# Transposes of the coming group, and the three gate steps behind them, one block later in a hand-written order

## The chip, the cores and the metric

The kernel runs on one core of one Trainium2 chip. The metric is the device time of one execution in microseconds (us). The median of three runs of the kernel before is 592.28 us (591.86 to 592.6).

## The reference, cut to what matters

An image batch of 32 samples is cut into 36 patches of 768 values each, projected to 256 values and normalised; a class token and 77 text tokens are added, so a sample is T = 114 tokens of D = 256. Then come two residual layers: a causal linear attention, and a softmax attention whose four projections are a mixture of experts.

```python
h = h + attn(layernorm(h))        # linear attention, 16 heads of 16
h = h + ffn(layernorm(h))         # softmax attention with mixture projections

# inside ffn, per sample:
pooled = x.mean(axis=1)
logits = relu(pooled @ gw1.T + gb1) @ gw2.T + gb2
top_vals, top_idx = top_k(logits, 2)
gates = softmax(top_vals)
# each of q, k, v, o:
main   = x @ Wm.T
xv     = (x @ V[idx].T) * S[idx]
expert = sum over the two experts of gate * (xv @ U[idx].T)
out    = main + expert + b
```

The gate of a sample must be known before its expert part can be scaled; the main part and the product with V need only x.

## The kernel before, in words

The samples go in eight groups of four (G = 4). The linear layer of the groups is numbered g = 0 to 7, the mixture layer g = 8 to 15. A turn i (0 to 15) attends with group i, prepares group i+1 (its q, k, v) and begins group i+2 (normalising, transposing, its gate). Each turn has four blocks, one for each sample s = 0 to 3.

The order of the work on every engine is written out by hand: a table names, for each engine's queue, the steps of one turn, as (step, group relative to i, part). Turn 0 has its own table, turns 1 to 5 use LINEAR_ORDER, turns 6 to 13 MIXTURE_ORDER (lines 163 to 193), turns 14 and 15 two more. The function run (line 503) calls the steps in that order; each step waits on semaphores that other engines raise. Steps of the linear layer alone and of the mixture layer alone are left out where they don't apply.

The steps that the tables and the prediction name:

- LN (lines 938 and 1242): statistics on VectorE, then the reciprocal deviation and shift on GpSimd. LNX (868): ScalarE writes the normalised x into xn.
- XT (544, 810, 990): eight TensorE transposes of xn into two psA banks; ScalarE copies each bank to xnT; VectorE subtracts to get xnT_low and, for a mixture group, sums over tokens into pooled.
- G part 0 (634, 844): the product of pooled with gw1, and a relu on ScalarE. Part 1 (640, 1002, 849, 1263): the logits on TensorE, the top two on VectorE, an exponential on ScalarE and a chain of nine small GpSimd instructions that ends in gwide. Part 2 (645, 1007): a transpose of gwide on TensorE, and four VectorE products that write cT.
- XV parts 0 to 2 (651, 1013): the products with V for q, k and v; VectorE scales each by cT into xvs. QK and V (554, 574): the projections of the next group, which read xvs.
- M, MT, MX (620, 628, 971, 983): scores without softmax, their row maxima (mtop, then two small steps that write mrow) on VectorE, a transpose of mrow on TensorE, and the spread of it (mwide) on VectorE, which S (604) reads. KM and QM (1257, 1260): GpSimd splits k and q by head parity. SX: the exponential. AV, TN, TC: context, normalisation and its transposes. OV, OM: the output projection. HB (1283): GpSimd adds the output bias to hid.

Two psA banks are used in turn by QK, V, XT, G, XV, MT and OV, in the order of TensorE's table; a step that takes a bank waits until the step that had it two uses ago has been emptied (fill, line 519). So the table also sets whom a step waits for:

```python
def fill(bank, event_, g, n):
    if bank in occupant:
        ev, was, m = occupant[bank]
        ev.wait(pe, was, m)
    occupant[bank] = (event_, g, n)
```

GpSimd's table for these turns is QM, QM, KM, KM, G part 1, LN(3), HB(1); in turn 13 there is no group i+3, so LN falls away there.

Of the kernel before, what the change touches and what calls it, by code (L numbers as in the profile page):

```python
# [26 lines left out]
G = 4  # L27
# [63 lines left out]
def blocks_of(g):  # L91
# [71 lines left out]
MIXTURE_ORDER = dict(  # L163
    pe=(
# [8 lines left out]
    ),  # L173
    act=(
# [4 lines left out]
    ),  # L179
    dve=(  # L180
# [1352 lines left out]
```

## Time and profile before

| what | value |
|---|---|
| median of three runs | 592.28 us |
| the profiled execution, its own time | 592.84 us |
| its span, first to last instruction | 589.9 us |
| TensorE matmul busy | 558.9 us (95%) |
| VectorE busy | 421.5 us (71%) |
| ScalarE busy | 257.7 us (44%) |
| GpSimd busy | 243.0 us (41%) |
| mean granted TensorE clock | 0.990 of full speed |

The time of an execution is that of the whole launch; the span is what lies between the first and the last instruction in the trace. Busy times add up all instructions of an engine; matmul ends are modelled, so a busy TensorE need not be at its peak. In the rows further down PE is TensorE (PEld its weight loads), DVE VectorE, ACT ScalarE, POOL GpSimd; a row of the timeline gives start, length, engine, line, operation, output and inputs, and in brackets the idle time ahead of it and what ended that.

### The profile page before, as it was taken

The numbers are of one execution on the slowest core, as the hardware profiler recorded it, in microseconds if no ns is written. First come the engines' busy times: TensorE is split into PE (matmuls) and PEld (weight loads), VectorE is DVE, ScalarE is ACT, GpSimd is POOL, SyncE is SP. The second block draws the span as 40 slices with busy tenths as digits, with TensorE's granted clock in tenths as the row PEclk, the third lists the DMA queues.
The fourth block names the chain that finished last, engine by engine and source line by source line (L and its number), as shares of the span: only waits on it lengthen the run. The fifth ranks groups of instructions, "written<-read, shape, count | busy, mean of one in ns | idle before, by whom it ended". The sixth has DMA issues, their size and how long they took to land.

```text
span 589.9 us, 14579 instructions
## 1 busy us (share of the span) xinstructions
PE 558.9 (95%) x6022; PEld 441.0 (75%) x6022; DVE 421.5 (71%) x1045; ACT 257.7 (44%) x511; POOL 243.0 (41%) x278
## 2 busy tenths in 40 slices
PE   6789999999999999999999999999999999999797
PEld 2567777888877878776677787787887877787576
DVE  7768899898887788666567576485576676674764
ACT  2354446265463553413544435435345444425242
POOL 6375437143270534354544543433525335417000
PEclk9889999999999999999999999999999999999999
DMA  8340622000000000000000001000010010010012
GB/s 307 109 157 2 188 105 74 1 11 11 1 11 2 1 2 1 2 1 2 2 2 1 3 1 33 2 30 5 2 34 1 2 33 1 1 33 2 2 34 64
DMA packets 10605, 18.81 MB, mean 32 GB/s; under 512 B 1902, under 2 KB 7966, under 8 KB 10541
## 3 DMA queue, kind: packets, MB, share of 16 engines
q1 hardware_dynamic: 9819, 17.80, 9.0%
q8 instruction: 48, 0.79, 0.5%
q0 software_dynamic: 672, 0.05, 0.2%
q14 instruction: 16, 0.13, 0.1%
q10 hardware_dynamic: 50, 0.04, 0.0%
HBM read 12.94 MB, written 3.74 MB: 28 GB/s over the span
## 4 chain that ended last, share of the span: by engine, by line
PE 83%; DVE 11%; ACT 3%; DMA 1%; issue 1%; SPq 0%; POOL 0%; DVEq 0%; ACTq 0%
PE psA L540 38%; PE psS L597 14%; PE psO L540 9%; PE psO L676 9%; PE psN L687 5%; DVE mtop L974 4%; PE psN L697 2%; PE psS L615 2%; PE psA L550 2%; PE psA L631 1%; DVE mrow L980 1%; DMA hid<-z 1%; DVE probs L966 1%; DVE stat L946 1%; DMA wraw<-in_w_proj 1%
## 5 line engine op out<-in xcount | busy, mean ns | idle before, releaser
L1253 POOL TENSOR_SCALAR q_half<-q_full,parity 128x456 f32<-128x456 f32 x62 | 90.2, 1465 | 101.2 <-ACT q_full L821 86.0
L974 DVE TENSOR_REDUCE mtop<-psS 114x8 f32<-114x912 f32 x64 | 67.9, 1102 | 9.5 <-PE psS L597 9.4
L966 DVE TENSOR_TENSOR probs<-psS,mask 114x912 f32<-114x912 f32 x64 | 67.7, 1101 | 7.7 <-PE psS L597 7.7
L597 PE MATMUL psS<-q_half,k_full 32*114 32x228 f32 x1024 | 64.0, 361 | 1.1 <-DVE probs L966 0.7
L841 ACT ACTIVATE probs<-psS 114x912 f32<-114x912 f32 x64 | 56.1, 930 | 20.4 <-PE psS L597 20.4
L676 PE MATMUL psO<-probs,v_ext 114*32 114x114 f32 x2048 | 63.2, 264 | 0.0
L1253 POOL TENSOR_SCALAR k_half<-k_full,parity 128x456 f32<-128x456 f32 x32 | 45.2, 1423 | 39.6 <-ACT k_full L821 39.6
L676 PEld LDWEIGHTS psO<-probs,v_ext 114*32 114x32 f32 x2048 | 47.5, 109 | 13.1 <-issue 6.9
L855 ACT ACTIVATE avT<-psO 128x456 f32<-128x456 f32 x64 | 35.3, 552 | 49.6 <-PE psO L676 48.2
L1245 POOL TENSOR_TENSOR rstd<-ve,nhalf 114x4 f32<-114x4 f32 x16 | 16.7, 1045 | 96.7 <-DVE mneg L953 67.1
L597 PEld LDWEIGHTS psS<-q_half,k_full 32*114 32x114 f32 x1024 | 45.8, 172 | 7.9 <-issue 4.1
L832 ACT ACTIVATE v_ext<-psA 114x512 f32<-114x512 f32 x32 | 19.1, 597 | 57.9 <-PE psA L540 57.9
L1031 DVE RECIPROCAL rden<-psN 114x16 f32<-114x16 f32 x32 | 8.2, 255 | 45.2 <-PE psN L687 45.2
L687 PE MATMUL psN<-ident,avT 128*114 128x128 f32 x256 | 38.9, 274 | 1.5 <-ACT avT L855 1.5
L865 ACT ACTIVATE ctx_high<-psN,cols 128x114 fp32r<-128x114 f32 x64 | 19.2, 353 | 43.2 <-PE psN L697 43.0
L687 PEld LDWEIGHTS psN<-ident,avT 128*114 128x114 f32 x256 | 29.8, 134 | 9.1 <-issue 6.3
L872 ACT ACTIVATE xn<-hid,shiftn,rstd 114x256 f32<-114x256 f32 x62 | 32.1, 592 | 4.6 <-POOL shiftn L1247 4.6
L597 PE MATMUL psS<-k_half,q_full 32*114 32x228 f32 x512 | 33.3, 373 | 0.4
L540 PE MATMUL psO<-lw_o,ctxT 128*114 128x256 f32 x128 | 32.9, 380 | 0.0
L985 DVE TENSOR_TENSOR mwide<-psA,minus_slot 128x456 fp32r<-128x456 f32 x32 | 20.2, 632 | 16.0 <-PE psA L631 15.9
L1033 DVE TENSOR_TENSOR ctxt<-psN,rden 114x256 f32<-114x256 f32 x64 | 27.2, 425 | 2.2
L827 ACT ACTIVATE expo<-psA 128x456 f32<-128x456 f32 x32 | 17.6, 550 | 21.2 <-PE psA L540 21.2
(258 smaller groups left out, 1392.8 us busy)
## 6 DMA issues: line engine op xcount, KB each, us to landing
xin<-in_xin SPq DMA_DIRECT2D x9, 896.0 KB, 5.9
out<-hid SPq DMA_DIRECT2D x7, 308.0 KB
hid<-z SPq DMA_DIRECT2D x9, 128.0 KB, 2.7
out<-hid SPq DMA_DIRECT2D x7, 144.0 KB
wraw<-in_w_proj SPq DMA_DIRECT2D x2, 384.0 KB, 3.6
rows<-in_rows SPq DMA_DIRECT2D x1, 512.0 KB, 5.9
gath<-in_coeff,idx POOLq DMA_INDIRECT x20, 3.6
out<-hid SPq DMA_DIRECT2D x4, 77.0 KB
```

The source lines that it names most:

```text
L540: mm = nc.tensor.matmul(ps, lhsT, rhs, start=first and n == 0, stop=last and n == len(products) - 1, skip_group_check=shared)
L597: mm = nc.tensor.matmul(psS[0:T, r, 2 * cc * T:2 * (cc + 1) * T].rearrange("p (a t) -> p a t", a=2), full[stays][g % 2][rows, cc, cols], h ...
L676: mm = nc.tensor.matmul(psO[VW * (h % 4):VW * (h % 4 + 1), (h // 4) * T:(h // 4 + 1) * T], v_ext[g % 2][:, s, h], probs[s % 2][:, r * SLOT ...
L687: mm = nc.tensor.transpose(psN[0:T, n * 128:(n + 1) * 128], avT[:, n], ident[:])
L841: nc.scalar.activation(of_pair(probs[s % 2], p), pair(p), ACT.Exp).then_inc(probs_ready.of(g).sem, 1)
L855: nc.scalar.activation(avT[:].rearrange("p g t -> p (g t)"), psO[:, 0:GT], ACT.Copy).then_inc(avT_ready.sem, 1)
L872: nc.scalar.activation(xn[:, s], hid[:, sample(g, s)], ACT.Identity, bias=shiftn[:, s:s + 1], scale=rstd[:, s:s + 1]).then_inc(xn_ready.se ...
L966: nc.vector.tensor_tensor(of_pair(probs[s % 2], p), pair(p), mask[:].unsqueeze(1).unsqueeze(1).broadcast_to([T, 2, SLOTS, T]), ALU.mult).t ...
L974: nc.vector.tensor_reduce(mtop[s][:, 2 * p:2 * p + 2], pair(p), AX.X, ALU.max).then_inc(max_done.sem, 1)
L985: nc.vector.tensor_tensor(mwide[s][:], ring("MT", g, s, 0)[:, 0:T].unsqueeze(1).broadcast_to([128, SLOTS, T]), minus_slot[:].unsqueeze(2). ...
L1033: nc.vector.tensor_tensor(ctxt[:], ps[:, :, 0:HD], rden[:].unsqueeze(2).broadcast_to([T, HEADS, HD]), ALU.mult).then_inc(ctx_ready.sem, 1)
L1253: ins = nc.gpsimd.tensor_scalar(half[tensor][g % 2][:, cc, par], full[tensor][g % 2][:, cc], parity[:, par:par + 1], None, ALU.mult)
```

## The change

Three of the four queues of MIXTURE_ORDER are reordered; GpSimd's stays. XT of group i+2 goes from the end of block 1 to the end of block 2 on TensorE, ScalarE and VectorE. Gate part 0 goes from block 2 to block 3 (behind V part 0). Gate part 1 goes, in block 3, from ahead of V part 0 to behind M(1,0) on TensorE and VectorE, and on ScalarE from between the two V parts to behind the second. Gate part 2 goes, in block 4, from ahead of XV part 0 to behind it on TensorE. Nothing is added or removed.

```diff
@@ -163,26 +163,26 @@
 MIXTURE_ORDER = dict(
     pe=(
         ("AV", 0, 0), ("S", 0, 1), ("OV", -1), ("QK", 1, 0), ("TN", 0, 0), ("OUT", -1, 3), ("M", 0, 2),
-        ("OM", -1, 0), ("QK", 1, 1), ("MT", 0, 2), ("TC", 0, 0), ("XT", 2),
-        ("AV", 0, 1), ("S", 0, 2), ("QK", 1, 2), ("G", 2, 0), ("TN", 0, 1), ("OUT", 0, 0), ("M", 0, 3),
-        ("OM", -1, 1), ("QK", 1, 3), ("MT", 0, 3), ("TC", 0, 1),
-        ("AV", 0, 2), ("S", 0, 3), ("G", 2, 1), ("V", 1, 0), ("TN", 0, 2), ("OUT", 0, 1), ("M", 1, 0),
-        ("OM", -1, 2), ("V", 1, 1), ("MT", 1, 0), ("TC", 0, 2),
-        ("AV", 0, 3), ("S", 1, 0), ("G", 2, 2), ("XV", 2, 0), ("TN", 0, 3), ("OUT", 0, 2), ("M", 1, 1),
+        ("OM", -1, 0), ("QK", 1, 1), ("MT", 0, 2), ("TC", 0, 0),
+        ("AV", 0, 1), ("S", 0, 2), ("QK", 1, 2), ("TN", 0, 1), ("OUT", 0, 0), ("M", 0, 3),
+        ("OM", -1, 1), ("QK", 1, 3), ("MT", 0, 3), ("TC", 0, 1), ("XT", 2),
+        ("AV", 0, 2), ("S", 0, 3), ("V", 1, 0), ("G", 2, 0), ("TN", 0, 2), ("OUT", 0, 1), ("M", 1, 0),
+        ("G", 2, 1), ("OM", -1, 2), ("V", 1, 1), ("MT", 1, 0), ("TC", 0, 2),
+        ("AV", 0, 3), ("S", 1, 0), ("XV", 2, 0), ("G", 2, 2), ("TN", 0, 3), ("OUT", 0, 2), ("M", 1, 1),
         ("OM", -1, 3), ("XV", 2, 1), ("XV", 2, 2), ("MT", 1, 1), ("TC", 0, 3),
     ),
     act=(
-        ("AV", 0, 0), ("SX", 0, 1), ("QK", 1, 0), ("LNX", 2), ("QK", 1, 1), ("TC", 0, 0), ("XT", 2),
-        ("AV", 0, 1), ("SX", 0, 2), ("QK", 1, 2), ("G", 2, 0), ("QK", 1, 3), ("TC", 0, 1),
-        ("AV", 0, 2), ("SX", 0, 3), ("V", 1, 0), ("G", 2, 1), ("V", 1, 1), ("TC", 0, 2),
+        ("AV", 0, 0), ("SX", 0, 1), ("QK", 1, 0), ("LNX", 2), ("QK", 1, 1), ("TC", 0, 0),
+        ("AV", 0, 1), ("SX", 0, 2), ("QK", 1, 2), ("QK", 1, 3), ("TC", 0, 1), ("XT", 2),
+        ("AV", 0, 2), ("SX", 0, 3), ("V", 1, 0), ("G", 2, 0), ("V", 1, 1), ("G", 2, 1), ("TC", 0, 2),
         ("AV", 0, 3), ("SX", 1, 0), ("TC", 0, 3),
     ),
     dve=(
         ("SX", 0, 1), ("OV", -1), ("TN", 0, 0), ("OUT", -1, 3), ("M", 0, 2), ("QK", 1, 0), ("OM", -1, 0),
-        ("QK", 1, 1), ("MX", 0, 2), ("TC", 0, 0), ("XT", 2),
+        ("QK", 1, 1), ("MX", 0, 2), ("TC", 0, 0),
         ("SX", 0, 2), ("TN", 0, 1), ("OUT", 0, 0), ("M", 0, 3), ("QK", 1, 2), ("OM", -1, 1), ("QK", 1, 3), ("MX", 0, 3),
-        ("TC", 0, 1),
-        ("SX", 0, 3), ("G", 2, 1), ("TN", 0, 2), ("OUT", 0, 1), ("M", 1, 0), ("OM", -1, 2), ("MX", 1, 0),
+        ("TC", 0, 1), ("XT", 2),
+        ("SX", 0, 3), ("TN", 0, 2), ("OUT", 0, 1), ("M", 1, 0), ("G", 2, 1), ("OM", -1, 2), ("MX", 1, 0),
         ("TC", 0, 2), ("LN", 3),
         ("SX", 1, 0), ("G", 2, 2), ("XV", 2, 0), ("TN", 0, 3), ("OUT", 0, 2), ("M", 1, 1), ("OM", -1, 3),
         ("XV", 2, 1), ("MX", 1, 1), ("XV", 2, 2), ("TC", 0, 3),
```

## Rows read from the trace of the kernel before

**Rows 1.** Head of the profile page.
```profile
span 589.9 us, 14579 instructions
```

**Rows 2.** Busy time by stretch: turn 11 and turn 13 (span, then busy of each engine, clock, DMA).
```profile
396.60:437.35 40.75, 40.25 (x441) 32.02 (x440) 27.00 (x70) 18.25 (x34) 17.41 (x20) 1.00 0.04 13
...
478.10:520.00 41.90, 40.10 (x439) 31.86 (x439) 27.32 (x59) 18.36 (x34) 16.19 (x18) 1.00 0.04 11
```

**Rows 3.** Timeline of turn 11 (start, us, what), ends of blocks 1 and 2.
```profile
406.87 0.64 ACT L821 ACTIVATE q_full<-psA,bias_qs 128x456 f32<-128x456 f32 x1 [2.07 <-PE psA L540]
...
407.57 1.00 PE L550 MATMUL psA<-ident,xn 114*128 114x114 f32 x8 [0.44 <-ACT q_full L821]
...
418.04 0.64 ACT L821 ACTIVATE k_full<-psA,cols 128x456 f32<-128x456 f32 x1 [4.36 <-PE psA L540]
...
418.23 0.99 PE L676 MATMUL psO<-probs,v_ext 114*32 114x114 f32 x32
```

**Rows 4.** Timeline of turn 11, block 4.
```profile
431.56 0.60 DVE L1010 TENSOR_SCALAR cT<-psA,cols 128x4 f32<-128x4 f32 x4
...
431.57 0.60 PE L687 MATMUL psN<-ident,avT 128*114 128x128 f32 x4
...
436.23 0.62 DVE L1017 TENSOR_TENSOR xvs<-psA,cT 128x456 f32<-128x456 f32 x1
...
436.90 0.14 PEld L631 LDWEIGHTS psA<-ident,mrow 114*128 114x128 f32 x1 [0.30 <-DVE xvs L1017]
```

**Rows 5.** Timeline of turn 13, end of block 3.
```profile
508.23 2.35 POOL L1286 TENSOR_TENSOR hid<-hid,rows 114x1024 f32<-114x1024 f32 x1
...
508.33 2.28 DVE L980 TENSOR_TENSOR mrow<-mtop,mrow 114x16 f32<-114x16 f32 x1
...
510.76 0.29 PE L631 MATMUL psA<-ident,mrow 114*128 114x114 f32 x1 [1.31 <-DVE mrow L980]
```

**Rows 6.** Timeline of turn 11, end of block 3.
```profile
426.79 0.17 DVE L980 TENSOR_TENSOR mrow<-mtop,mrow 114x16 f32<-114x16 f32 x1
...
427.53 0.14 PEld L631 LDWEIGHTS psA<-ident,mrow 114*128 114x128 f32 x1
```

**Rows 7.** Timeline of turn 11, block 3: the gate's steps on VectorE, ScalarE, GpSimd.
```profile
420.55 0.16 DVE L1004 MAX8 top<-psA 4x8 f32<-4x8 f32 x1 [0.77 <-PE psA L643]
...
420.83 0.15 DVE L1006 FIND_INDEX8 topi<-top,psA 4x8 uint32<-4x8 f32 x1
...
423.02 0.60 ACT L832 ACTIVATE v_ext<-psA 114x512 f32<-114x512 f32 x1 [0.83 <-PE psA L540]
...
423.51 0.18 ACT L851 ACTIVATE gexp<-gdiff 4x1 f32<-4x1 f32 x1
...
423.86 0.22 POOL L1274 TENSOR_SCALAR gden<-gexp 4x1 f32<-4x1 f32 x1 [1.87 <-ACT gexp L851]
...
426.33 0.28 POOL L1281 COPY gwide<-gates 4x128 f32<-4x128 f32 x1
...
427.95 0.60 ACT L832 ACTIVATE v_ext<-psA 114x512 f32<-114x512 f32 x1 [4.25 <-PE psA L540]
```

**Rows 8.** Timeline of turn 8, end of block 3.
```profile
305.54 0.18 DVE L980 TENSOR_TENSOR mrow<-mtop,mrow 114x16 f32<-114x16 f32 x1
...
305.86 0.29 PE L631 MATMUL psA<-ident,mrow 114*128 114x114 f32 x1 [0.26 <-DVE mrow L980]
```

**Rows 9.** Chain that ended last, in order of time, turn 11: gate step 1.
```profile
420.39 0.13 PE psA L643 x2
```

**Rows 10.** Timeline of turn 13, block 4: gate step 2.
```profile
512.97 0.13 PEld L648 LDWEIGHTS psA<-ident,gwide 4*128 4x128 f32 x1
...
513.47 0.61 DVE L1010 TENSOR_SCALAR cT<-psA,cols 128x4 f32<-128x4 f32 x4 [0.97 <-PE psA L648]
```

**Rows 11.** Timeline of turn 11, block 4: HB and the subtraction behind it.
```profile
433.06 2.39 POOL L1286 TENSOR_TENSOR hid<-hid,rows 114x1024 f32<-114x1024 f32 x1
...
435.80 0.18 DVE L980 TENSOR_TENSOR mrow<-mtop,mrow 114x16 f32<-114x16 f32 x1
```

## The prediction

> **What bounds the kernel now.** I read the page's header first [rows 1], then busy time by stretch, one stretch for each turn of the loop that uses the edited table (turns 6 to 13; a turn works on group i, in four blocks, one a sample). TensorE is busy 40.25 of the 40.75 us of a settled turn [rows 2]; turns 9 to 12 are alike, and turn 13 takes 41.90. So the time of these turns is the sum of TensorE's work plus the few places where its queue stands still, and none of that work is added or removed. The question is only which waits go and which come.
>
> The timeline of turn 11 (396.60 to 437.35) shows two places. First, at the end of block 1 the transposes of x (XT) wait 0.44 us for ScalarE to empty the bank of the product just before, QK(1,1) [rows 3]. Second, in block 4 VectorE works without a gap from the layer-norm statistics through the gate's scaling cT, the scaled xvs, the maxima M(1,1) and the second xvs, which ends at 436.85; the transpose MT(1,1), behind it on TensorE, loads its weights at 436.90, 0.30 us after its weight queue ran dry [rows 4]. There VectorE, not TensorE, sets the next step, with no slack: what delays cT delays the turn.
>
> Turn 13 has a third place. VectorE's small subtraction for mrow lasts 2.28 us where it normally lasts 0.17; it ends at 510.61, just after GpSimd's HB addition (508.23 to 510.58), and MT(1,0) stands 1.31 us on TensorE [rows 5, 6]. This happens in this turn alone, because no layer norm is left for GpSimd to do between the gate and HB.
>
> **The change, part by part.** *XT moved to the end of block 2.* The same eight transposes go with their two ScalarE copies and four VectorE steps. The wait does not go: in block 2 the bank is that of QK(1,3), whose emptying runs from 418.04 to 418.68 while the next TensorE work could begin at 418.23; XT would start some 0.06 after the end, as in block 1, 0.5 us of standing [rows 3]. In block 1 the distance is the same, so 0 gained in turns 7 to 13. VectorE's four steps leave block 1, where nobody waited for them, and fall beside block 3's first products. No DMA and no SyncE or GpSimd entry is moved by the table.
>
> *Gate step 0* moves from block 2 to block 3, same products: 0. On ScalarE its relu follows the emptying of V(1,0), which starts at 423.02 [rows 7], and step 1 asks for it only behind M(1,0): no wait.
>
> *Gate step 1* (logits, top two) moves behind M(1,0) on TensorE and on VectorE. On VectorE it is now queued behind the maxima: its max and index steps took from 420.55 to 420.98, 0.43 us [rows 7], and behind them wait OM(-1,2) and, through the bank's turn, MT(1,0). In turns 9 to 12 the subtraction ends at 426.96 and MT loads at 427.53 [rows 6]: 0.35 us later for the top two (the two overlap by 0.09) is still in time, so 0. In turn 8 (and 7) no OM stands between; MT already waits 0.26 for the subtraction [rows 8], so it will wait 0.35 more, less the 0.13 that step 1 took on TensorE ahead of M [rows 9]: +0.2 each.
>
> *The gate's chain* then ends later. ScalarE does the exponential after emptying V(1,1) now, not V(1,0). From the start of that emptying: 0.49 to the exponential (423.02 to 423.51), 0.18 for it, 0.17 to GpSimd, 2.75 for GpSimd's chain (423.86 to 426.61), 3.59 in all [rows 7]. V(1,1) is emptied from 427.95, so the gate will be there at 431.54 instead of 426.61.
>
> *Gate step 2* now stands behind XV(2,0), where today the transposes TN begin at 431.57 [rows 4]. Gate and TensorE arrive together; what hid 4.9 us is gone. From the load of the gate's transpose to cT took 0.50 us in turn 13, where nothing else delayed it [rows 10]. A load at 431.55 gives cT at 432.05, against 431.56 today: 0.5 late. As that VectorE stretch is contiguous, xvs and MT(1,1) come 0.5 late too. The lower bound is 0.1 (the gate is hidden, and only ScalarE's extra 0.18 us ahead of the context copy moves the statistics); the upper 0.8, since GpSimd's spans and the step to TensorE are not known to 0.3. I take 0.5, nearest to the measured row. Turns 9 to 12: 4 x 0.5 = +2.0. Turn 8: 0.5 + 0.2 = +0.7. Turn 7, where xvs waits for TensorE today and part of the lateness is absorbed: +0.5. Turn 6, without M and MT, only has step 2 on TensorE's own path: +0.2. These last two are estimates (0 to 0.9 and 0 to 0.5).
>
> *HB in turn 13.* GpSimd takes HB up after the gate's chain, so it moves from 508.23 to about 513.2, away from the subtraction at 508.33 and before the next one. By the coincidence of ends in [rows 5] that stall of 1.31 goes; the late cT gives 0.5 back: -0.8. The Trainium skill, SBUF — State Buffer, section Who interferes with whom, states that a VectorE instruction with two SBUF inputs and a GpSimd instruction that reads SBUF exclude each other for the whole instruction; the subtraction has two such inputs. By that rule the stall goes wherever HB goes. Taken as slowness of that subtraction itself, it would stay, and the sum would be 1.3 higher.
>
> **Sum:** 0.2 + 0.5 + 0.7 + 2.0 - 0.8 = +2.6 us. The profiled execution took 592.84 (span 589.9 [rows 1] and 2.9 around it), 0.56 above the median 592.28; it becomes 595.4, and the median 594.9.
>
> **Rivals.** *The gate stays hidden* (not slower). Place: step 2 of block 4. If the gate's copy reaches TensorE while XV(2,0)'s last product still runs, cT follows the statistics as now and only 0.1 is lost. The point is about 0.3 us: the chain must end by 431.25 or so, not 431.54. Then turns 6 to 13 give 0 + 0.1 + 0.3 + 4 x 0.1 - 1.2 = -0.4: 591.9 to 592.3, no change. For it: 0.3 us is within what I know of GpSimd's spans; against it: four links of the chain are measured, and all lie behind V(1,1).
>
> *HB meets another subtraction* (slower by more). HB runs 433.06 to 435.45 in turn 11, and block 4's subtraction starts at 435.80, only 0.35 later [rows 11]. HB follows the layer norm's two steps on GpSimd, and those now stand directly behind a gate chain that ends 4.9 us later. If HB slid more than 0.35 us further than VectorE's chain does, the subtraction would wait for its end; by turn 13's row up to 1.3 a turn, but with a small overrun some 0.3: 5 x 0.3 = +1.5, 596.4. Against it: VectorE's chain hangs on the same gate and slides by 0.5, while the layer norm's end moves by 0.1, so the margin should grow. The skill's section named above makes this the place to look for harm from the change; the trace shows no such collision in block 4 today.
>
> *The turn-13 stall stays* where it is: +3.9, 596.2. Against it: the ends coincide to 0.03 us.
>
> *XT finds its bank empty.* If block 2 let XT run without waiting, 8 x 0.44 = 3.5 at most would come back. With all of that and the gate hidden the time would be near 588.5; with the gate late 591.4. Against it: [rows 3].
>
> **How the numbers follow.** A measurement of this kernel tells about 0.2%, 1.2 us, from no change. My forecast with its bounds (slower by 1.2 to 5) has 0.60; the gate hidden 0.20, nearly all within 0.2%; HB in the way 0.06 and the stall staying 0.05, both slower; XT without a wait 0.09, most of it faster. That gives slower 0.71, same 0.21, faster 0.08. The range runs from the hidden gate to the upper bounds (4 x 0.8 with 0.9, 0.9 and 0.3 for turns 8, 7 and 6, less 0.5 in turn 13, near +4.8): 592.0 to 597.0, which leaves XT's case and the far tail out.
>
> **What the profile after would show.** Right: XT's wait of about 0.4 us at the end of block 2, now for k_full; in turns 9 to 12 VectorE idle between the statistics and cT, waiting for the gate's transpose; MT(1,1) waiting on xvs some 0.5 us; a settled turn of about 41.2 us instead of 40.75; in turn 13 the subtraction at 0.17 us and no wait of MT(1,0). Wrong: settled turns still at 40.8 (the gate was hidden), or XT without a wait, or a subtraction of more than 0.2 us in block 4.

## The result, and the profile after

The kernel after takes 595.45 us (median of 5 runs, 594.97 to 595.9); before, beside it on the same chip, 592.6 (591.86 to 592.75). The ratio is 1.0051, with a 95% interval of 1.004 to 1.0063: slower, by 2.85 us where 2.6 was forecast. The profiled execution of after took 595.9 us, with a span of 592.7 (592.84 and 589.9 before).

First the page's head, then busy time by stretch for turns 11 and 13 (span, then PE, PEld, DVE, ACT, POOL, clock, DMA), as [rows 1, 2].

```profile
span 592.7 us, 14579 instructions
...
399.80:440.94 41.14, 40.59 (x440) 31.90 (x439) 27.03 (x70) 18.22 (x34) 17.48 (x20) 1.00 0.04 13
482.06:523.20 41.14, 40.59 (x441) 31.89 (x440) 25.09 (x60) 18.23 (x34) 16.25 (x18) 1.00 0.04 13
```

Turn 13 is now as long as turn 11. One trap: TensorE's busy time rose with the turn, 40.25 to 40.59, though its work is the same. The products are drawn overlapping (those of XV(2,0) start every 0.21 and last 0.37), so a delay behind one of them falls first into its drawn end, and the loss hardly shows as idle time. From here on a turn's length is taken from the start of its first AV(0,0) product to that of the next; so counted, turn 11 of before is 40.79, and turn 13 is 42.15 in place of the 41.90 of [rows 2], whose stretch ends 0.26 ahead of the next AV. All lengths in us, from the timelines:

| turn | before | after | e1 | e2 | e3 | e4 | e5 | e6 | e7 | e8 | e9 |
|---|---|---|---|---|---|---|---|---|---|---|---|
| 6 | 28.48 | 29.12 | 29.41 | 29.12 | 28.47 | 28.48 | 29.21 | 29.12 | 29.20 | 28.39 | 28.03 |
| 7 | 36.81 | 37.48 | 37.52 | 37.53 | 37.00 | 36.28 | 37.02 | 36.68 | 37.78 | 36.61 | 36.20 |
| 8 | 38.31 | 38.94 | 38.95 | 38.95 | 38.30 | 38.50 | 38.80 | 39.17 | 39.66 | 38.66 | 38.12 |
| 9 to 12, mean | 40.77 | 41.13 | 41.13 | 41.13 | 40.76 | 40.64 | 41.13 | 41.12 | 41.41 | 40.52 | 39.94 |
| 13 | 42.15 | 41.14 | 41.12 | 41.14 | 40.63 | 40.63 | 42.61 | 41.14 | 41.42 | 40.52 | 39.90 |
| sum 6 to 13 | 308.84 | 311.20 | 311.52 | 311.25 | 307.42 | 306.45 | 312.14 | 310.59 | 313.69 | 306.25 | 302.02 |

Turns 6 to 13 lose 2.36 us: +0.64, +0.67, +0.63, four times +0.36, and -1.01. The span's other 0.4 or so lies outside the change: turn 6 starts 0.58 later (212.00, not 211.42), the stretch behind turn 13 is about 0.1 shorter. That start differs between profiled executions, from 210.76 (e6) to 213.12 (e9), though the tables of the earlier turns are the same in all of them; so differences of a microsecond or two between single spans say little, and the turns are what to compare.

Within turn 11 the blocks, by the starts of their AV, were 11.94, 9.73, 9.91 and 9.21 us and are 10.50, 10.69, 10.38 and 9.57. Blocks 1 to 3 together are as before (31.58, now 31.57): what left blocks 1 and 2 stands in 2 and 3. All of the 0.36 is lost in block 4.

Timeline of turn 11 after, ends of blocks 1 and 2, as [rows 3]:

```profile
410.11 0.64 ACT L821 ACTIVATE q_full<-psA,bias_qs 128x456 f32<-128x456 f32 x1 [2.07 <-PE psA L540]
410.30 0.99 PE L676 MATMUL psO<-probs,v_ext 114*32 114x114 f32 x32
...
419.37 0.64 ACT L821 ACTIVATE k_full<-psA,cols 128x456 f32<-128x456 f32 x1 [4.03 <-PE psA L540]
...
420.06 1.00 PE L550 MATMUL psA<-ident,xn 114*128 114x114 f32 x8 [0.44 <-ACT k_full L821]
```

At the end of block 1 TensorE goes on to AV without a wait. At the end of block 2 XT waits the same 0.44 us, for k_full in place of q_full.

Timeline of turn 11 after, block 4 (from 431.37), as [rows 4, 11], with the gate's last step on GpSimd and its transpose:

```profile
434.50 0.28 POOL L1281 COPY gwide<-gates 4x128 f32<-4x128 f32 x1
...
434.60 0.36 PE L540 MATMUL psA<-xnT,vT_q_upper 128*128 128x456 f32 x1
...
434.89 0.13 PEld L648 LDWEIGHTS psA<-ident,gwide 4*128 4x128 f32 x1 [0.31 <-issue]
...
435.05 0.65 PE L687 MATMUL psN<-ident,avT 128*114 128x128 f32 x4
...
435.15 0.61 DVE L1010 TENSOR_SCALAR cT<-psA,cols 128x4 f32<-128x4 f32 x4 [0.19 <-PE psA L648]
...
436.36 2.40 POOL L1286 TENSOR_TENSOR hid<-hid,rows 114x1024 f32<-114x1024 f32 x1
...
439.39 0.17 DVE L980 TENSOR_TENSOR mrow<-mtop,mrow 114x16 f32<-114x16 f32 x1
...
439.82 0.62 DVE L1017 TENSOR_TENSOR xvs<-psA,cT 128x456 f32<-128x456 f32 x1
...
440.50 0.14 PEld L631 LDWEIGHTS psA<-ident,mrow 114*128 114x128 f32 x1 [0.49 <-DVE xvs L1017]
```

Counted from the block's start: cT begins at 3.78 (3.42 before), the last xvs at 8.45 (8.09), and MT(1,1) loads at 9.13 (8.76). The lateness of cT goes through VectorE's stretch undiminished. Who makes cT late can't be read here, since the gate ends (434.78) 0.11 us before its transpose loads: both the gate and XV(2,0), which stands ahead of that transpose, could be what it waits for. HB ends at 438.76, 0.63 us ahead of the subtraction: no collision in this turn.

Timeline of turn 13 after, as [rows 5]:

```profile
512.14 0.17 DVE L980 TENSOR_TENSOR mrow<-mtop,mrow 114x16 f32<-114x16 f32 x1
...
513.24 0.26 PE L631 MATMUL psA<-ident,mrow 114*128 114x114 f32 x1
...
517.11 2.36 POOL L1286 TENSOR_TENSOR hid<-hid,rows 114x1024 f32<-114x1024 f32 x1
```

HB has moved behind the late gate, the subtraction takes 0.17 us, and MT(1,0) waits for nothing.

### The profile page after: what moved, and what is told of

The parts are those of the page before. It is cut to its first block, busy times and chain, and to the rows that moved or that the text cites. A ratio compares the mean times of both kernels' runs of the same rounds, so it can differ in the third digit from the quotient of the medians.

```text
span 592.7 us, 14579 instructions
## 1 busy us (share of the span) xinstructions
PE 561.3 (95%) x6022; PEld 439.9 (74%) x6022; DVE 419.1 (71%) x1045; ACT 257.3 (43%) x511; POOL 243.5 (41%) x278
## 4 chain that ended last, share of the span: by engine, by line
PE 79%; DVE 15%; ACT 2%; DMA 2%; issue 1%; SPq 0%; POOL 0%; DVEq 0%
PE psA L540 36%; PE psS L597 13%; PE psO L676 9%; PE psO L540 8%; DVE mtop L974 5%; PE psN L687 4%; PE psN L697 2%; PE psS L615 2%; PE psA L550 2%; DVE xvs L1017 2%; DVE probs L966 1%; PE psA L631 1%; DVE cT L1010 1%; DMA wraw<-in_w_proj 1%; DMA hid<-z 1%
## 5 line engine op out<-in xcount | busy, mean ns | idle before, releaser
L1270 POOL CAST topf<-topi 4x2 f32<-4x2 uint32 x8 | 1.4, 174 | 61.3 <-DVE topi L1006 61.3
```

## The experiments

All ratios are to the kernel before, on the same chip. Diffs show the entries of MIXTURE_ORDER that move.

**e1_gate_alone.** The kernel before with only the gate's steps at their new places; XT stays at the end of block 1.

```diff
 pe:   -("QK", 1, 2), ("G", 2, 0), ("TN", 0, 1)     +("V", 1, 0), ("G", 2, 0), ("TN", 0, 2)
       -("S", 0, 3), ("G", 2, 1), ("V", 1, 0)       +("G", 2, 1), ("OM", -1, 2)
       -("G", 2, 2), ("XV", 2, 0)                   +("XV", 2, 0), ("G", 2, 2)
 act:  -("G", 2, 0), ("QK", 1, 3)
       -("V", 1, 0), ("G", 2, 1), ("V", 1, 1)       +("V", 1, 0), ("G", 2, 0), ("V", 1, 1), ("G", 2, 1)
 dve:  -("SX", 0, 3), ("G", 2, 1)                   +("M", 1, 0), ("G", 2, 1), ("OM", -1, 2)
```

> The kernel before with only the three gate steps at their new places; the transposes of x stay in block 1. If the loss comes from the gate's chain arriving late (my theory), this alone costs what the whole change cost: about +0.36 us in each of turns 9 to 12, +0.6 in each of turns 6 to 8, -1.0 in turn 13, near 595 us, ratio to before 1.004 to 1.005. If the loss comes from the transposes' new place, it runs as before (592.6, ratio 1.000 within 0.001).

Measured: 594.54 us, ratio 1.0041 [1.0028, 1.0054]. Every turn from 7 on is within 0.04 us of after's. The loss comes with the gate's steps; from turn 7 on XT's move gives and costs nothing. In turn 6 e1 is 0.29 longer than after: there XT's move does win something.

**e2_exp_sooner.** The kernel after, with ScalarE's part of gate step 1 ahead of the emptying of V(1,1).

```diff
 act:  -("V", 1, 1), ("G", 2, 1), ("TC", 0, 2)
       +("G", 2, 1), ("V", 1, 1), ("TC", 0, 2)
```

> The changed kernel with one swap on ScalarE: the gate's exponential ahead of the emptying of V(1,1) in place of behind it. By the late gate, the chain starts some 0.7 us sooner (as soon as GpSimd has the difference of the top two), cT no longer waits for it, and turns 9 to 12 lose about 0.15 in place of 0.36 each; turn 6 about 0.3 less, turn 13 0.2 less: near 594.0, 1.2 to 1.6 under the changed kernel. If the loss is only that gate step 2 stands elsewhere on TensorE, or that ScalarE's order moves the context copies, nothing changes (595.4).

Measured: 594.89 us, ratio 1.004 [1.0027, 1.0053]; no turn differs from after by over 0.05 us. The gain that I expected isn't there. Timeline of e2, turn 11, block 4 (from 431.84):

```profile
434.25 0.28 POOL L1281 COPY gwide<-gates 4x128 f32<-4x128 f32 x1
...
435.36 0.13 PEld L648 LDWEIGHTS psA<-ident,gwide 4*128 4x128 f32 x1 [0.31 <-issue]
...
435.62 0.61 DVE L1010 TENSOR_SCALAR cT<-psA,cols 128x4 f32<-128x4 f32 x4 [0.26 <-PE psA L648]
```

The gate is there 2.69 us after the block's start (3.41 in after), yet its transpose loads at 3.52 as in after, and cT begins at 3.78 as in after. A gate that is 0.7 us sooner changes nothing, so the recorded reason for the loss, the late chain, falls. The new theory: it is step 2's place on TensorE, behind XV(2,0).

**e5_step2_behind_xv** puts that to the test: the kernel before with this one entry moved, the gate ready long before.

```diff
 pe:   -("S", 1, 0), ("G", 2, 2), ("XV", 2, 0), ("TN", 0, 3)
       +("S", 1, 0), ("XV", 2, 0), ("G", 2, 2), ("TN", 0, 3)
```

> The kernel before with one entry moved: on TensorE's queue gate step 2 stands behind XV(2,0) instead of ahead of it. Everything else, XT and gate steps 0 and 1 among it, stays where it was, so the gate is ready some 5 us before step 2. Theory A (place: the transpose of the gate is late because it stands behind XV(2,0)'s products on TensorE, whenever the gate itself is ready): cT, xvs and MT(1,1) come as late as after the change; turns 9 to 12 go from 40.77 to 41.1 us each (+0.36), turns 7 and 8 by about +0.4 (their other half was gate step 1), turn 13 from 42.15 to about 42.5, turn 6 by +0.3 to 0.6: some +2.5 to +3 us in all, 594.6 to 595.1 beside 592.1 for the kernel before. Theory B (the recorded prediction: the gate's chain itself arrives late): with an early gate nothing is lost, turns 9 to 12 stay at 40.77, the time within 0.3 us of the kernel before.

Measured: 595.26 us, ratio 1.0054 [1.004, 1.0068]: as great a loss as after's, with one entry. Its parts aren't all the same: turns 9 to 12 are, but turn 13 keeps its stall, and turns 7 and 8 lose less (0.21 and 0.49). Timeline of e5, turn 11, block 4 (from 431.09), and its first XV(2,1) product in turn 6:

```profile
238.57 0.47 PE L540 MATMUL psA<-xnT_low,vT_k_upper 128*128 128x456 f32 x1 [0.43 <-DVE xvs L1017]
...
429.29 0.28 POOL L1281 COPY gwide<-gates 4x128 f32<-4x128 f32 x1
...
434.61 0.13 PEld L648 LDWEIGHTS psA<-ident,gwide 4*128 4x128 f32 x1 [0.31 <-issue]
...
434.87 0.61 DVE L1010 TENSOR_SCALAR cT<-psA,cols 128x4 f32<-128x4 f32 x4 [0.27 <-PE psA L648]
...
439.54 0.62 DVE L1017 TENSOR_TENSOR xvs<-psA,cT 128x456 f32<-128x456 f32 x1
...
440.21 0.14 PEld L631 LDWEIGHTS psA<-ident,mrow 114*128 114x128 f32 x1 [0.49 <-DVE xvs L1017]
```

The gate lies ready for 5 us; its transpose loads at 3.52, cT begins at 3.78, MT(1,1) loads at 9.12: after's block 4 to 0.01 us, and turns 9 to 12 are after's. Theory A holds. The first line answers for turn 6: with step 2 behind XV(2,0), the ring of two banks gives XV(2,1) the bank of XV(2,0), not of step 2, and it waits for the first xvs. XV(2,1) starts 5.42 us into its block there and in after, 4.69 in before.

**e6_after_ln_last.** The kernel after with VectorE's statistics at the turn's end and HB early (e4's edit, below), to see whether it is they that hold cT.

```diff
 dve:  -("TC", 0, 2), ("LN", 3)                     +("XV", 2, 2), ("TC", 0, 3), ("LN", 3)
 pool: -("G", 2, 1), ("LN", 3), ("HB", 1)           +("QM", 1, 1), ("HB", 1), ("KM", 1, 0)
```

> The kernel after with VectorE's statistics LN(3) moved from ahead of block 4's SX and gate step 2 to the end of the turn, and GpSimd's HB moved ahead to behind QM(1,1), as in e4. If cT of block 4 waits for the transpose of the gate behind XV(2,0) (place), VectorE's earlier end gives nothing there: turns 9 to 12 stay at 41.1 us, against 40.64 of e4, the same +0.4 to +0.5 over e4 as after has over before; sum of turns 6 to 13 near 299.5, time near 593. If instead it is VectorE's statistics that end last ahead of cT (the 0.36 us comes from them), the turns fall to the 40.65 of e4 and the time to 590.1. Turn 13 at 41.1 or less by either.

Measured: 593.61 us, ratio 1.0029 [1.0018, 1.0039]. Timeline of e6, turn 11, block 4 (from 429.53):

```profile
433.05 0.13 PEld L648 LDWEIGHTS psA<-ident,gwide 4*128 4x128 f32 x1 [0.31 <-issue]
...
433.31 0.61 DVE L1010 TENSOR_SCALAR cT<-psA,cols 128x4 f32<-128x4 f32 x4 [2.20 <-PE psA L648]
```

VectorE now stands 2.20 us, and the load is again at 3.52 and cT at 3.78. Turns 9 to 13 stay at 41.1: cT waits for the transpose behind XV(2,0). What e6 wins over after within these turns it wins in turn 7 (0.80 us), and it gives 0.23 back in turn 8. The sum of turns 6 to 13 is 310.59; the 299.5 of the expectation is a slip, since turns 6 to 8 of after (105.54) and five of 41.1 already make 311.0.

**e7_late_gate_before_xv.** e2 with step 2 back ahead of XV(2,0): what the late gate costs without the swap on TensorE.

```diff
 pe:   -("XV", 2, 0), ("G", 2, 2), ("TN", 0, 3)     +("G", 2, 2), ("XV", 2, 0), ("TN", 0, 3)
 act:  -("V", 1, 1), ("G", 2, 1), ("TC", 0, 2)      +("G", 2, 1), ("V", 1, 1), ("TC", 0, 2)
```

> The kernel after with ScalarE's gate step 1 ahead of V(1,1) (as in e2), and with gate step 2 back ahead of XV(2,0) on TensorE. So the gate is late (its chain ended at 434.53 in turn 11 of e2, 431.35 being the end of S(1,0) there) and TensorE's queue stands on it with XV(2,0) behind. Theory A (in the changed order the gate arrives just when XV(2,0) ends, and the swap in TensorE's table is what covers it): TensorE stands at gate step 2 for the time from S(1,0)'s end to the end of the chain, 0.5 to 2 us by turn, and the turns 9 to 12 become longer than 41.1, by an estimate 41.3 to 42.5; time 595 to 602. If the gate is in fact there by then (no stall), the turns return to 40.8 and the time to 591 to 592.5, turn 13's stall being gone too.

Measured: 597.47 us, ratio 1.0086 [1.0071, 1.0102]. Timeline of e7, turn 11, block 4 (from 433.05):

```profile
435.46 0.28 POOL L1281 COPY gwide<-gates 4x128 f32<-4x128 f32 x1
...
435.88 0.19 PE L648 MATMUL psA<-ident,gwide 4*128 4x4 f32 x1 [0.68 <-POOL gwide L1281]
```

In this place TensorE does stand for the gate, 0.68 us, and turns 9 to 12 are 41.41, 0.64 over before. So once the gate's steps are a block later, the swap is the cheaper of two losses: 0.36 instead of 0.64 a turn. (The expectation puts the end of S(1,0) in e2 at 431.35; by the timeline it is 434.00, so the gate was due 0.5 us behind it there, at the lower end of the stall expected.)

**e3_hb_first.** The kernel before with HB first on GpSimd, for turn 13's stall.

```diff
 pool: -("LN", 3), ("HB", 1)                        +("HB", 1), ("QM", 1, 0)
```

> The kernel before with HB moved on GpSimd from the end of the turn to its start (so one turn's boundary later, at nearly the same time, but not beside the subtraction of turn 13). If HB blocks the subtraction, turn 13's subtraction falls from 2.28 to 0.17 us and its wait of 1.31 us goes; in turn 7, where a 0.65 us subtraction lies beside the last weight remainders on GpSimd, up to 0.5 more: 590.8 to 591.3, ratio 0.997 to 0.998. If that subtraction is slow for itself, no change (592.6).

Measured: 591.08 us, ratio 0.9985 [0.9976, 0.9993]; turn 13 goes from 42.15 to 40.63, the others stay within 0.2. Timeline of e3, turn 13, end of block 3, and ahead of it two lines of turn 7, block 4:

```profile
274.27 2.38 POOL L1286 TENSOR_TENSOR hid<-hid,rows 114x1024 f32<-114x1024 f32 x1
...
275.77 0.91 DVE L978 CAST mrow<-mtop 114x16 fp32r<-114x16 f32 x1
...
509.45 0.17 DVE L980 TENSOR_TENSOR mrow<-mtop,mrow 114x16 f32<-114x16 f32 x1
...
510.41 0.26 PE L631 MATMUL psA<-ident,mrow 114*128 114x114 f32 x1
```

The subtraction that took 2.28 us beside HB [rows 5] takes 0.17 without it, and MT doesn't wait. The stall was HB's place and nothing in the subtraction itself. The up to 0.5 us expected from turn 7 didn't come: it is 0.19 longer. HB now lies beside the first of the two small steps there, the one that copies mtop into mrow: it lasts 0.91 us where it takes 0.17 undisturbed (e4, e6), and ends 0.03 behind HB. That step reads one tensor, not two.

**e4_ln_last_hb_mid.** The kernel before with the statistics last in VectorE's turn, so that cT need not follow them, and HB behind QM(1,1). Its diff is that of e6.

> The kernel before with the layer norm's statistics moved on VectorE from the end of block 3 to the end of the turn, and HB on GpSimd behind the second QM. If VectorE's stretch in block 4 (statistics, cT, xvs, maxima, xvs) sets MT(1,1), cT comes about 1.1 us sooner, MT(1,1) no longer waits: 0.1 gained in each of turns 9 to 12, 0.5 in turn 8, 0.5 in turn 7, and 1.3 in turn 13 from HB: near 590.0, ratio 0.995 to 0.997. If TensorE alone sets block 4, only the 1.3 of HB is gained (591.3).

Measured: 590.09 us, ratio 0.9964 [0.9952, 0.9976]. Turns 9 to 12 are 0.13 shorter, turn 7 0.53 and turn 13 1.52, as expected or a little more; turn 8, where 0.5 was to be gained, is 0.19 longer. The time is less than that of both kernels.

**e8_e4_av_ahead_of_xt.** e4 with XT behind AV(0,1) on TensorE and ScalarE: whether the 0.44 us wait is for a bank alone.

```diff
 pe:   -("TC", 0, 0), ("XT", 2), ("AV", 0, 1), ("S", 0, 2)
       +("TC", 0, 0), ("AV", 0, 1), ("XT", 2), ("S", 0, 2)
 act:  -("XT", 2), ("AV", 0, 1)                     +("AV", 0, 1), ("XT", 2)
```

> The kernel of e4 (statistics last on VectorE, HB early on GpSimd, all else as before) with XT in block 1 moved one step on, behind AV(0,1) on TensorE and on ScalarE. Theory (XT's wait of 0.44 us is for the bank of QK(1,1) and nothing else, so any step that needs no such bank can cover it): AV(0,1) runs in the gap, XT's wait is gone, and QK(1,2) waits about 0.27 us instead, as the pooled sums and banks come one AV later: turns of 40.4 to 40.5 instead of 40.64, 8 turns by 0.1 to 0.25: 588.2 to 589.2 where e4 had 590.09. If the wait is for something other than the bank (ScalarE's queue, which AV's copy then delays too), it only moves and the turns stay at 40.6 or grow.

Measured: 589.49 us, ratio 0.9955 [0.9942, 0.9969]. Timeline of e8, turn 11, block 2:

```profile
407.41 0.99 PE L676 MATMUL psO<-probs,v_ext 114*32 114x114 f32 x32
408.33 1.00 PE L550 MATMUL psA<-ident,xn 114*128 114x114 f32 x8
...
409.56 0.94 PE L597 MATMUL psS<-q_half,k_full 32*114 32x228 f32 x16
...
410.79 0.48 PE L540 MATMUL psA<-xnT_low,mT_k_upper 128*128 128x456 f32 x1 [0.29 <-DVE pooled L997]
```

XT starts without a wait, and QK(1,2) waits 0.29 us for the bank of XT's first half instead: 0.12 us a turn won in turns 9 to 12, at the lower end of what was expected. Turns 7 and 8 are 0.33 and 0.16 longer than in e4, and the time lies 0.3 above the expected range. The intervals of e4 and e8 overlap, so it is the turns that tell them apart.

**e9_tn_ahead_of_qk.** e8 with TN(0,1) ahead of QK(1,2).

```diff
 pe:   -("S", 0, 2), ("QK", 1, 2), ("G", 2, 0), ("TN", 0, 1), ("OUT", 0, 0)
       +("S", 0, 2), ("TN", 0, 1), ("QK", 1, 2), ("G", 2, 0), ("OUT", 0, 0)
```

> The kernel of e8 with one entry of TensorE's queue moved: in block 2 TN(0,1) (0.6 us of TensorE's work, ready once ScalarE has copied the context) stands ahead of QK(1,2) instead of behind it. In e8 QK(1,2) waits 0.29 us for the bank of XT's first half, which VectorE's sum into pooled empties last. Theory (every stall of this queue is a matter of what stands next in it, so work that needs no such bank covers it): the 0.29 us go, turns of 40.25 instead of 40.51, 8 x 0.25 = 2 us less at most: 587.5 to 588.5 where e8 had 589.49. If TN is not ready in time there, or if the late QK(1,2) makes later products wait (its copy on ScalarE, then the next use of the bank), the wait only moves and the turns stay at 40.5 or more.

Measured: 585.43 us, ratio 0.9876 [0.9859, 0.9892]; turns of 39.94, 0.58 below e8 where 0.25 was expected, and a time 2.1 below the expected range. Timeline of e9, turn 11, block 2:

```profile
408.01 0.93 PE L597 MATMUL psS<-q_half,k_full 32*114 32x228 f32 x16
...
408.87 0.65 PE L687 MATMUL psN<-ident,avT 128*114 128x128 f32 x4
409.28 0.46 PE L540 MATMUL psA<-xnT_low,mT_k_upper 128*128 128x456 f32 x1
```

The wait is gone: from S(0,2) to what follows it takes 0.86 us (408.01 to 408.87), in e8 1.23 (409.56 to 410.79). A further 0.17 comes from TN's new neighbour: 0.41 us from TN to QK, where in e8 from TN to the scores of M(0,3) it was 0.58 (413.34 to 413.92). That second part the expectation lacked. This version is the shortest here, 1.2% below before.

## Why the prediction was right, point by point

- **XT, 0: right.** The wait stayed 0.44 for k_full, and e1 without XT's move has after's turns from turn 7 on.
- **Steps 0 and 1 in turns 9 to 12, 0: right.** Blocks 1 to 3 are as long as before. In turn 8 MT(1,0) now waits 0.37 us for the top two, where it waited 0.26 for the subtraction [rows 8]; of that turn's +0.63, e5 (step 2 alone) has 0.49, which leaves 0.14 for step 1 (0.2 forecast). Turn 7 has +0.67, of which e5 has 0.21. No run was made for the other 0.46; 0.36 of it lies in block 4 (10.58 us, 10.22 in e5), and the traces show where, in the point on HB below.
- **The gate's chain: the time right, its role wrong.** I put its end at 431.54, 3.40 after the block's start; it came at 3.41. But the step "gate and TensorE arrive together", with the lateness laid to the chain, failed: e2 and e5 have the gate 0.7 and 5 us sooner and lose the same 0.36. TensorE reaches step 2 at 3.52 whoever is ready, and that alone is too late for cT.
- **0.5 a turn: measured 0.36.** The term was made of a load at 3.41 and 0.50 from load to cT [rows 10]; the load came at 3.52 and cT 0.26 behind it. VectorE stood ready in turn 13 too (0.97 us idle [rows 10]), but there the load lay in front of the transpose by 0.19 us (512.97, 513.16), which fell into the end of S(1,0)'s products. Behind XV(2,0) they are 0.03 apart (434.89, 434.92). So this part of the 0.50 belonged to the old place. From cT on, the forecast path (xvs, MT(1,1)) held to 0.01 us.
- **The rival "the gate stays hidden", 592: its condition was wrong.** I said that a gate ready 0.3 us sooner would lose only 0.1. E5 has it 5 us sooner and loses the full 0.36. The 0.20 that I gave this rival rested on the wrong cause; the lower bound of 0.1 a turn belonged to no case of this change.
- **Turn 6, +0.2: measured +0.64.** The step "only has step 2 on TensorE's own path" failed: the table also deals out banks, and the swap gave XV(2,1) the bank of XV(2,0), which the first xvs empties (a wait of 0.43 us in e5), in place of that of step 2. XV(2,1) starts 0.73 later in block 4, and the block is 0.74 longer. The gate does hold TensorE up in this turn of after (the load comes 3.66 us into the block, 3.33 in e2 and e5), and that costs nothing: e2's turn is 29.12 too.
- **Turn 13, -0.8: measured -1.01**, the stall going as forecast. Its size was taken as the wait of 1.31 us; without it the turn is 1.52 shorter (e3, e4), and 0.51 comes back with the late cT. The Trainium skill (SBUF — State Buffer, section Who interferes with whom) states that a VectorE instruction with two SBUF inputs and a GpSimd instruction that reads SBUF exclude each other for the whole instruction. The runs agree: 2.28 us beside HB, 0.17 in after and e3, where HB lies elsewhere; in e5, where HB stays, the stall stays, and turn 13 is 0.46 longer than before.
- **HB against another subtraction: it did not come** in turns 9 to 12; the margin grew from 0.35 to 0.63 us, as argued. But in turn 7 GpSimd has three more subtractions to do, the last remainders of the weights (L1344), and VectorE's small steps meet those, in before too (0.65 us for the subtraction). The prediction, which saw no such collision in block 4, passed over this turn. The late gate moves HB and the three behind it 0.56 us later in the block (HB from 3.95 to 4.51). Timeline of turn 7, block 4, in after (from 268.03):

```profile
276.80 0.73 POOL L1344 TENSOR_TENSOR uT_o_lower<-uT_o,uT_o_upper 128x256 fp32r<-128x256 f32 x1
...
276.92 0.65 DVE L980 TENSOR_TENSOR mrow<-mtop,mrow 114x16 f32<-114x16 f32 x1
```

The same in e5 (from 268.24):

```profile
276.45 0.74 POOL L1344 TENSOR_TENSOR uT_o_lower<-uT_o,uT_o_upper 128x256 fp32r<-128x256 f32 x1
...
277.25 0.18 DVE L980 TENSOR_TENSOR mrow<-mtop,mrow 114x16 f32<-114x16 f32 x1
```

In after the subtraction ends 9.54 us into the block, in e5 9.19: 0.35 of the 0.36. In e6, where HB is done early and the remainders are out of the way, both small steps take 0.17, and that is the 0.80 that e6 wins in this turn.

The sum, +2.6, met +2.36 because its errors partly cancel: 0.44 and 0.17 too little in turns 6 and 7, against 0.07 too much in turn 8, 0.57 in turns 9 to 12 and 0.21 in turn 13. That is luck, and so is a part of the agreement of the medians (+2.85), which takes in whatever differs outside these turns.

## What to carry to other kernels

When two causes fall due within 0.1 us of each other, a trace can't say which holds the next step: make one of them early by itself (e2, e5) before building on either. In an order written by hand, price a step by its place: who stands ahead of it, which neighbour covers its weight load, and which bank it leaves to the next. A late input can cost nothing, and an input that lies ready for 5 us can still come late.

## What the hardware showed that I had not expected

The gate's small transpose was free in its old place and isn't in its new one. TensorE's timelines, block 4 of turn 11, first before:

```profile
429.35 0.94 PE L597 MATMUL psS<-q_half,k_full 32*114 32x228 f32 x16
430.12 0.17 PE L648 MATMUL psA<-ident,gwide 4*128 4x4 f32 x1
430.22 0.47 PE L540 MATMUL psA<-xnT_low,vT_q_upper 128*128 128x456 f32 x1
...
431.36 0.37 PE L540 MATMUL psA<-xnT,vT_q_upper 128*128 128x456 f32 x1
```

Then after, where XV(2,0) follows S(1,0) directly:

```profile
432.59 0.94 PE L597 MATMUL psS<-q_half,k_full 32*114 32x228 f32 x16
433.46 0.47 PE L540 MATMUL psA<-xnT_low,vT_q_upper 128*128 128x456 f32 x1
```

From S(1,0) to XV(2,0) it is 0.87 us with the transpose in between and 0.87 without. Behind XV(2,0) the same transpose costs: from that step's last product to TN was 0.21 us (431.36 to 431.57) and is 0.45 (434.60 to 435.05), its weight load standing 0.31 as "issue" after the product in front. The weight loads show the same stand of 0.30 where XV(2,0) follows S(1,0) in after and where TN follows S(0,2) in e9. All three lie between products on few rows (4 or 32) and products on 128, and before, the transpose lay inside such a stand. Whether the change of rows causes it was not tested; the load behind the transpose itself stands 0.15 us at most. Rows alone don't account for every such stand: in turn 11 of after the first load of gate step 0 stands 0.34 us (425.53), with products on 128 rows on both sides of it and nothing that the trace shows it waiting for.
